# First dense stage in pairs of groups, and weights and edge masks set up in one block

## The edit

The steps of `dense_first` stay those of one group, except that variance, root and shift are now made for two groups at once, with 8 columns instead of 4; the two groups' other steps are placed one by one (`a` and `b`). There are 49 pairs, and `PLAN` has new places for the whole first stage, with ten indirect transfers in a pair from pair 27 on. Buffers: the input and second-layer tiles 5 instead of 4, `x1` 4 instead of 3, the small tiles 3 pairs instead of 5 groups.

`load_weights` and `load_edges` no longer open a block each: they keep their engine programs, and `set_up` runs the first part of the masks, then the weights, then the rest of the masks (the selection matrices `e.sel`), in one block.

```diff
 def load_weights(nc, ctx, tmp, a):
...
-        w2t = tmp.enter_context(nc.psum_tensor("w2t", [P, D], F32))
+    w2t = tmp.enter_context(nc.psum_tensor("w2t", [P, D + 1], F32))
...
-        @block.vector
+    @keep(programs, "vector")
...
 PLAN = {
-    "dense_first": (106.5, 11.08, {
-        "load": 0.00, "stats0": 1.53, "var0": 3.08, "rstd0": 16.10, "shift0": 20.08, "norm0": 22.05, "tr0": 22.65,
...
-    "map": (54, 5),
-    "p0": (99.6, 22.15, {
...
-    "q0": (723.84, 0.95, 3.0),
-    "l01": (834.5, 16.62, {
...
+    "dense_first": (83.3, 23.75, {
+        "loada": 0.00, "stats0a": 9.80, "loadb": 6.78, "stats0b": 18.59, "var0": 20.54, "rstd0": 25.58,
+        "shift0": 33.82, "norm0a": 36.53, "tr0a": 39.82, "turn0a": 39.68, "mm0a": 40.62, "s0a": 42.74, "y0a": 48.86,
...
+    "map": (27, 10),
+    "p0": (93.3, 23.73, {
...
+    "q0": (776.55, 0.95, 3.0),
+    "l01": (883.8, 15.82, {
...
 def dense_first(nc, w, e, x_dram, t2_dram, t3_dram):
...
-    NS, NH, NT, NQ = 4, 3, 2, 5
+    NS, NT, NQ = 5, 2, 3
+    pairs = groups // 2
-    X1, X3 = fl.sb("x1", [P, TG, D], 3), fl.sb("x3", [P, TG, D], 3)
+    X1, X3 = fl.sb("x1", [P, TG, D], 4), fl.sb("x3", [P, TG, D], 3)
-    small = norm_stages(fl, groups, range(3), NQ)
+    small = norm_stages(fl, 2 * TG, range(3), NQ)
...
             def stage(u):
                 pool.wait_ge(var_ready[k], u + 1)
-                past(pool, h_ready[k], u + 1 - NQ)
-                pool.tensor_tensor(at(RS, u)[:, :], at(VE, u)[:, :], w.half[:, 0:TG], ALU.pow).then_inc(rstd_ready[k], 1)
+                past(pool, h_ready[k], 2 * (u + 1 - NQ))
+                pool.tensor_tensor(at(RS, u)[:, :], at(VE, u)[:, :], w.half[:, :], ALU.pow).then_inc(rstd_ready[k], 1)
...
-                dve.wait_ge(bn_ready[k], u + 1)
+                dve.wait_ge(bn_ready[k], 2 * (u + 1))
...
-        yield from paced(groups, plan, [
+        yield from paced(pairs, plan, sum((halves(stage, name) for stage, name in (
...
+            (var(0), "var0"), (shift(0), "shift0"), (var(1), "var1"), (var(2), "var2"), (shift(2), "shift2")])
...
+def set_up(nc, weights, edges):
+
+    def between(engine, eng):
+        parts = edges[engine](eng)
+        next(parts)
+        weights[engine](eng)
+        next(parts, None)
...
 def gnn_kernel(nc, a, out):
-        w = load_weights(nc, ctx, a)
-        e = load_edges(nc, ctx, w, a)
+        ph = Phase(nc, "mask")
+        e = edge_buffers(nc, ctx, a)
+        w = load_weights(nc, ctx, ph.ctx, a)
+        load_edges(nc, ph, e, w, a)
+        set_up(nc, w.programs, e.programs)
+        ph.end()
```

More of the change, by code:

```diff
@@ new lines, in load_weights @@
+    w2raw, b0, b1b, b4 = (tmp.enter_context(nc.sbuf_tensor(n, [P, D], F32)) for n in ("w2raw", "b0", "b1b", "b4"))
+    att = [tmp.enter_context(nc.sbuf_tensor(f"att{k}", [P, n], F32))
+           for k, n in enumerate((D, D, C3 * P, C3 * P, D, D))]
+    prod = tmp.enter_context(nc.sbuf_tensor("prod", [P, 8, C3 * P], F32))
+    w2t = tmp.enter_context(nc.psum_tensor("w2t", [P, D + 1], F32))
+    lpart = [tmp.enter_context(nc.sbuf_tensor(f"lpart{k}", [3, 1, D + 2], BF16)) for k in range(3)]
+    lpartf = [tmp.enter_context(nc.sbuf_tensor(f"lpartf{k}", [3, 1, D + 2], F32)) for k in range(3)]
@@ new lines, in load_weights @@
+    lrest = tmp.enter_context(nc.sbuf_tensor("lrest", [3, 1, D + 2], F32))
+    lsum = tmp.enter_context(nc.sbuf_tensor("lsum", [3, 1, D + 2], F32))
+    part = [tmp.enter_context(nc.sbuf_tensor(f"part{k}", [3, 3, D], BF16)) for k in range(3)]
+    partf = [tmp.enter_context(nc.sbuf_tensor(f"partf{k}", [3, 3, D], F32)) for k in range(3)]
+    rest = tmp.enter_context(nc.sbuf_tensor("rest", [3, 3, D], F32))
+    parts_sum = tmp.enter_context(nc.sbuf_tensor("parts_sum", [3, 3, D], F32))
+    part_step = tmp.enter_context(nc.semaphore("part_step"))
@@ new lines, in load_weights, with rows @@
+    loaded = tmp.enter_context(nc.semaphore("weights_loaded"))
+    ident_step = tmp.enter_context(nc.semaphore("ident_step"))
+    prod_ready = tmp.enter_context(nc.semaphore("prod_ready"))
+    w2_turned = tmp.enter_context(nc.semaphore("w2_turned"))
+    programs = {}
+    def rows(ap):
+        return ap.rearrange("(a n) -> a n", a=1).to_broadcast([P, ap.shape[0]])
+    loads = [
+        (w.w0[:, 0:D], a["L0_gnn_W"]), (w.w1x[:, :], a["L1_gnn_W1"][0:D, :]),
+        (w.w1e[:, :], a["L1_gnn_W1"][D:2 * D, :]), (w.w1b[:, :], a["L1_gnn_W2"]),
+        (w2raw[:, :], a["L2_gnn_W"]), (w.w3[:, 0:C3 * P], a["L3_gnn_W1"]),
+        (w.w4[:, :, 0:D], a["L3_gnn_W2"].rearrange("(c p) n -> p c n", p=P)),
+        (b0[:, :], rows(a["L0_gnn_bias"])), (w.b1[:, :], a["L1_gnn_b1"].rearrange("(p a) -> p a", a=1)),
+        (b1b[:, :], rows(a["L1_gnn_b2"])), (w.b2[:, :], rows(a["L2_gnn_b"])),
+        (b4[:, :], rows(a["L3_gnn_bias2"])),
+    ] + [(w.b3[:, c:c + 1], a["L3_gnn_bias1"][c * P:(c + 1) * P].rearrange("(p a) -> p a", a=1))
+         for c in range(C3)] + [
+        (t[:, :], rows(a[n].rearrange("h d -> (h d)"))) for t, n in zip(att, (
+            "L0_gnn_att_src", "L0_gnn_att_dst", "L3_gnn_att_src1", "L3_gnn_att_dst1",
+            "L3_gnn_att_src2", "L3_gnn_att_dst2"))]
@@ new lines, in _ @@
+    @keep(programs, "sync")
+    def _(sp):
+        for dst, src in loads:
+            sp.dma_start(dst, src).then_inc(loaded, 16)
+    @keep(programs, "gpsimd")
+    def _(pool):
+        pool.memset(w.half[:, :], -0.5)
+        pool.memset(w.ones[:, :], 1.0)
+        pool.memset(w.b4_parts[:, :], 0.0)
+        pool.memset(w.bias_parts[:, :, :], 0.0)
+        pool.memset(w.b0_parts[:, :], 0.0)
+        pool.memset(w.ident[:, :], 0.0).then_inc(ident_step, 1)
+        pool.wait_ge(ident_step, 1)
+        pool.affine_select(out=w.ident[:, :], in_=w.ident[:, :], compare_op=ALU.not_equal, fill=1.0,
+                           base=0, pattern=[[-1, P]], channel_multiplier=1).then_inc(ident_step, 1)
@@ new lines, in _, with link @@
+    @keep(programs, "tensor")
+    def _(pe):
+        pe.wait_ge(ident_step, 2)
+        pe.wait_ge(loaded, 16 * len(loads))
+        pe.transpose(w2t[:, 0:D], w2raw[:, :], w.ident[:, :]).then_inc(w2_turned, 1)
+    @keep(programs, "vector")
+    def _(dve):
+        dve.wait_ge(loaded, 16 * len(loads))
+        folds = [(w.w0[:, 0:D], att[0][:, :], H0, w.w0[:, D:D + H0]),
+                 (w.w0[:, 0:D], att[1][:, :], H0, w.w0[:, D + H0:D + 2 * H0]),
+                 (w.w3[:, 0:C3 * P], att[2][:, :], H3, w.w3[:, C3 * P:C3 * P + H3]),
+                 (w.w3[:, 0:C3 * P], att[3][:, :], H3, w.w3[:, C3 * P + H3:C3 * P + 2 * H3])]
+        for c in range(C3):
+            folds.append((w.w4[:, c, 0:D], att[4][:, :], 1, w.w4[:, c, D:D + 1]))
+            folds.append((w.w4[:, c, 0:D], att[5][:, :], 1, w.w4[:, c, D + 1:D + 2]))
+        for n, (weight, row, heads, out) in enumerate(folds):
+            width = weight.shape[1]
+            dve.tensor_tensor(prod[:, n, 0:width], weight, row, ALU.mult).then_inc(prod_ready, 1)
+        for n, (weight, row, heads, out) in enumerate(folds):
+            width = weight.shape[1]
+            dve.wait_ge(prod_ready, n + 1)
+            last = dve.tensor_reduce(out, prod[:, n, 0:width].rearrange("p (h d) -> p h d", h=heads), AX, ALU.add)
+        last.then_inc(prod_ready, 1)
+        dve.wait_ge(prod_ready, len(folds) + 1)
+        dve.wait_ge(w2_turned, 1)
+        dve.tensor_copy(w.w2[:, :], w2t[:, 0:D])
+        dve.tensor_scalar(w.w2h[:, :], w2t[:, 0:D], 0.5, None, ALU.mult)
+        chain = Chain(dve, part_step)
+        def link(ins):
+            chain.upto(chain.add(ins))
+        dve.wait_ge(ident_step, 2)
+        link(dve.memset(lrest[:, 0, D:D + 2], 0.0))
+        link(dve.tensor_copy(lrest[:, 0, 0:D], b4[0:3, :]))
+        for k in range(3):
+            link(dve.tensor_copy(lpart[k][:, :, :], lrest[:, :, :]))
+            link(dve.tensor_copy(lpartf[k][:, :, :], lpart[k][:, :, :]))
+            if k < 2:
+                link(dve.tensor_tensor(lrest[:, :, :], lrest[:, :, :], lpartf[k][:, :, :], ALU.subtract))
+        link(dve.tensor_scalar(lsum[:, :, :], lpartf[0][:, :, :], w.ident[0:3, 0:1], None, ALU.mult))
+        for k in (1, 2):
+            link(dve.scalar_tensor_tensor(out=lsum[:, :, :], in0=lpartf[k][:, :, :], scalar=w.ident[0:3, k:k + 1],
+                                          in1=lsum[:, :, :], op0=ALU.mult, op1=ALU.add))
+        dve.tensor_copy(w.b4_parts[0:3, :], lsum[:, 0, :])
+        for k, bias in enumerate((b0, b1b, w.b2)):
+            link(dve.tensor_copy(rest[:, k, :], bias[0:3, :]))
+        for k in range(3):
+            link(dve.tensor_copy(part[k][:, :, :], rest[:, :, :]))
+            link(dve.tensor_copy(partf[k][:, :, :], part[k][:, :, :]))
+            if k < 2:
+                link(dve.tensor_tensor(rest[:, :, :], rest[:, :, :], partf[k][:, :, :], ALU.subtract))
+        link(dve.tensor_scalar(parts_sum[:, :, :], partf[0][:, :, :], w.ident[0:3, 0:1], None, ALU.mult))
+        for k in (1, 2):
```

(162 more changed lines are left out.)

141 lines of the change are left out of this document (46 added, 95 removed), and 22 rows, old and new, of the table PLAN.

## What the kernel has to compute

```python
h = jnp.maximum(_layernorm(x, axis=-1), 0.0)
x = x + _L0_gnn_ref(h, edge_index, L0_gnn_W, att_src, att_dst, bias)   # attention, z -> 0.5 z + 0.7 z sigmoid(z)
h = jnp.maximum(_layernorm(x, axis=-1), 0.0)
x = x + _L1_gnn_ref(h, edge_index, edge_attr_128, ...)                 # relu([h, agg] @ W1 + b1) @ W2 + b2
h = jnp.maximum(_layernorm(x, axis=-1), 0.0)
x = x + _L2_gnn_ref(h, edge_index, W, b)                               # leaky_relu((h + agg)/(1 + count) @ W.T + b)
h = jnp.maximum(_layernorm(x, axis=-1), 0.0)
x = x + _L3_gnn_ref(h, edge_index, W1, ..., W2, ...)                   # two attention convolutions
```

## Baseline

| | |
|---|---|
| median of three launches | 2523.3 us |
| profiled launch | 2523.88 us, its span 2522.2 us |
| busy over the span | VectorE 1873.4 (74%), GpSimd 1569.4 (62%), TensorE 1899.1 (75%), ScalarE 1550.9 (61%) |
| set-up, both blocks | 0 to about 65 us |
| first stage | about 65 to 1200 us |
| GpSimd, reciprocal roots of the first stage (L484) | 294, busy 313.0 us |
| GpSimd, indirect transfers L489 and L496 | 100 each, 1279 and 1338 ns, idle before them 36.1 and 37.6 us |

### Its profile

The page is one execution under the profiler, slowest core; times in us unless marked ns, Lnnn a source line. Parts: engine busy times, 40 slices in busy tenths (PEclk is TensorE's granted clock), DMA queues, the critical chain, the costliest instruction groups (busy, mean ns, idle before and its releaser), DMA issues. The chain is left out here.

```text
span 2522.2 us, 42408 instructions
## 1 busy us (share of the span) xinstructions
PE 1899.1 (75%) x12041; PEld 1558.9 (62%) x12041; DVE 1873.4 (74%) x5168; ACT 1550.9 (61%) x3752; POOL 1569.4 (62%) x1292
## 2 busy tenths in 40 slices
...
GB/s 27 79 150 149 153 157 152 158 139 81 55 151 140 138 146 141 129 157 129 204 235 232 171 179 195 198 170 89 86 168 158 155 157 124 81 42 30 100 156 99
DMA packets 232922, 344.36 MB, mean 137 GB/s; under 512 B 68279, under 2 KB 86224, under 8 KB 232691
## 3 DMA queue, kind: packets, MB, share of 16 engines
...
## 5 line engine op out<-in xcount | busy, mean ns | idle before, releaser
L723 POOL TENSOR_TENSOR db_rs<-db_ve,half 128x4 f32<-128x4 f32 x98 | 131.2, 1339 | 424.1 <-DVE db_ve L790 423.0
L78 ACT ACTIVATE da_h<-da_x,da_nm,da_rs 128x128 f32<-128x128 f32 x784 | 322.1, 487 | 103.8 <-DVE da_nm L72 103.7
L484 POOL TENSOR_TENSOR da_rs<-da_ve,half 128x4 f32<-128x4 f32 x294 | 313.0, 1076 | 56.4 <-DVE da_ve L617 53.5
L565 PE MATMUL da_p<-ident,da_h 128*128 128x128 f32 x1176 | 175.5, 288 | 137.8 <-DVE da_x L652 109.6
L565 PEld LDWEIGHTS da_p<-ident,da_h 128*128 128x128 f32 x1176 | 139.3, 148 | 166.5 <-DVE da_h L66 115.9
L414 DVE BATCH_NORM_STATS2 da_st<-da_x 128x6 f32<-128x256 f32 x588 | 223.4, 421 | 8.7 <-DMA da_x<-in_x_dram 6.4
L770 PE MATMUL db_pa<-db_ht,w 128*128 128x512 f32 x392 | 203.2, 644 | 20.5 <-ACT db_ht L738 20.5
L99 PE MATMUL db_pa<-w,db_c1t 128*128 128x130 f32 x1568 | 209.7, 281 | 0.0
L99 PEld LDWEIGHTS db_pa<-w,db_c1t 128*128 128x128 f32 x1568 | 198.6, 197 | 9.2 <-issue 6.4
L518 ACT ACTIVATE da_ht<-da_p 128x512 f32<-128x512 f32 x294 | 169.2, 595 | 43.4 <-PE da_p L565 41.7
L78 ACT ACTIVATE db_h<-db_x,db_nm,db_rs 128x128 f32<-128x128 f32 x392 | 160.7, 484 | 36.1 <-DVE db_nm L72 36.0
...
## 6 DMA issues: line engine op xcount, KB each, us to landing
...
```

The costliest lines, as they stand in the source:

```text
L78: last = act.activation(out[:, j, :], x[:, j, :], ACT.Relu, bias=nm[:, j:j + 1], scale=rs[:, j:j + 1])
L484: pool.tensor_tensor(at(RS, u)[:, :], at(VE, u)[:, :], w.half[:, 0:TG], ALU.pow).then_inc(rstd_ready[k], 1)
L565: last = pe.transpose(PS[k][:, j, :], at(H[k], u)[:, j, :], w.ident[:, :])
L723: pool.tensor_tensor(at(RS, u)[:, :], at(VE, u)[:, :], w.half[:, 0:TG], ALU.pow).then_inc(rstd_ready, 1)
```

## Forecast, written ahead of the run

In the first dense stage VectorE was taken as the limit early on, GpSimd between 700 and 900 us; 2523 - 40 - 10 - 12 + 10 = 2471 us, range 2436 to 2508.

## Timing with the edit

The kernel now needs 2.4% less time.

Four launches took 2459.91 to 2463.70 us, median 2461.1; the kernel before took 2522.6 (median of four). The ratio is 0.9758, with a 95% interval of 0.9741 to 0.9775: 61.5 us less, against 52 forecast, within the range. The profiled launch took 2462.01 us, its span 2460.3. Of the launches told further down, one of six of a kernel with its small instructions in halves took 3012.65 us, at a granted clock of 0.63 where its other five had 0.87, and stands in no comparison.

A forecast was written before the change was run, and what follows sets the result against it.

The forecast's parts named there:

- The set-up: Set-up before the first stage: 13.8 us of mask work move into VectorE's idle wait, weights start 1.5 us later; 12 us less.
- VectorE's variances and shifts: First dense stage: pairing halves 294 variances and 196 shifts, 31 and 15 us less; 40 of these 46 us taken.
- The wider roots: First dense stage, GpSimd: 294 roots of 1076 ns become 147 of eight columns; only 10 us of VectorE's waits counted gone.
- at a fixed cost: Bound for GpSimd's roots in the first stage: eight columns take as long as four, so GpSimd saves 157 us.
- at a cost per column: Bound for GpSimd's roots in the first stage: time grows with the columns, so GpSimd saves nothing.
- Filling, draining and ten transfers together: First stage: first pair needs two loaded groups, last drains in larger steps, ten transfers precede a root; 10 us more.
- The strongest way to the other side: First stage: double-length roots stall VectorE 74 us over 49 pairs, filling and draining cost 20 us; 2555 us; chance of slower 0.10.

## Looking back

### Why the prediction held in its total and missed in its terms

The change took the kernel from 2522.6 to 2461.1 us. The main cause is the root (the power -0.5 of the variances) on GpSimd: with eight columns in one instruction it takes 1704 ns, where two of four columns take 2226 (1113 each), and in the new order of the first stage that difference comes back in the time in full. With the roots alone put back into two instructions of four columns the kernel took 2535.0 us, 73.9 more than after, and GpSimd's roots took 74.2 us more: the whole gain and 12 us beyond it.

The terms that the runs give are: joint set-up alone, 2522.3 to 2508.6, -13.7 us; pairs, order and buffers with variances, roots and shifts still in two instructions of four columns, 2531.7, +23.1; the joint instructions, 2461.1, -70.6. Within the last, the roots undone alone cost 73.9 and VectorE's instructions undone alone 9.9; they don't add up: with the roots in halves, putting VectorE's in halves too cost nothing (2535.0 and 2531.7).

- **The set-up, forecast 12 us less.** Right in mechanism and nearly in size: 13.7 us with it alone. The mask work's last step before the selection matrices came at 44.7 us before and at 13.8 after, inside the wait for the weights, and the weights' first step came at 16.66 instead of 16.31, a delay of 0.35 us where 1.5 had been put. The first stage of the profiled launch began 15.1 us earlier.
- **VectorE's variances and shifts, forecast 40 us less, on the reading that VectorE is the limit early on.** The reading held for the early groups. With the old order and the joint set-up, VectorE was busy for 326.4 of the 337.6 us between the end of the 5th and of the 41st group, ahead of all transfers that find edge rows. With roots of only two columns in that order, GpSimd's roots there took 17 us less and the time only 5.4. With the whole change VectorE's work in these groups is 18 us less and the time 16.6, though the order changed too. What failed is the step from there to a term that stands by itself. The work shrank by 50.5 us, more than the 46 set down. With these instructions put back into halves, which overlap, 18 us of work came back and cost 9.9 us in the medians and 14.5 in the first stage of the profiled launches; with the roots in halves 16 us of it cost nothing. At the two rates, as an estimate, the 50.5 us are worth 28 to 40, and that only once the roots are joint.
- **The wider roots, forecast 10 us of VectorE's waits gone, with "at a fixed cost" and "at a cost per column" as bounds.** The mechanism was named, the term mis-sized, and this is the largest miss: putting the roots back costs 73.9 us. GpSimd's work on roots lies between the bounds, 64 us less than before, but the prediction credited it only with waits that the profile of before put on VectorE's shift. In that profile GpSimd's share had been visible in the later groups: 200 transfers, each 1.2 to 1.3 us with 0.3 us of its own issue behind most of them, roots between them, and idle time that ended mostly in "issue", which is work too. Roots of two columns in the old order took 37.2 us off (2508.6 to 2471.3), 35.1 of it in groups 41 to 90. What the profile of before could not show is that the new order puts the roots on the path in the early groups too: with the roots in halves, groups 5 to 41 took 351.0 us instead of 321.0.
- **Filling, draining and ten transfers together, forecast 10 us more.** Half right. The new order as a whole costs 23.1 us when the small instructions stay in halves. Filling is dearer: the 5th group ends 115.1 us into the first stage after and 107.7 in the old order. Draining isn't: from the end of the 90th group on, 63.2 us against 94.0. The wait for TensorE at the second layer's addition, 35 us after against 8 before, is part of what the order brought, though no run took it away by itself. No run shows the block of ten to cost anything: in two blocks of five, half a period apart, the kernel took 2520.2 us, 59.1 more. There five transfers stood between the first of a pair's roots and the other two, whose variances were ready. In the block of ten the three roots stand side by side ahead of the transfers. Other places for the transfers were not tried.
- **The strongest way to the other side: a root of eight at twice the cost, and more filling, 2555 us.** A root of eight at twice the cost is about the kernel with the roots in halves (2226 ns for eight columns), and it took 2535.0, slower than before. What divided the forecast from this rival was mainly one duration, the root's at eight columns, which no row of before had.

That the total came out 10 us from the median is partly luck. The joint instructions were forecast at 50 us and gave 70.6, the order at 10 us more and cost 23.1: errors of 20.6 and 13.1 us that point opposite ways. Open is what makes the new order dearer by 23 us (the pairs, the placing or the buffers), how much of VectorE's 50.5 us counts exactly, and the 5 us by which the unchanged rest was longer in the profiled run of after (1341.0 against 1332.6 to 1335.7 in all others).
